# Messages of a graph layer in unrolled steps of eight tiles, with Q rows of 32-node spans beside the edge weight

## The diff under test

A step has eight tiles, 98 steps are written out without loops, and there are four slots of eight tiles. Each pair of tiles has a span of 32 nodes that begins at its lowest target: SyncE loads the span's 32 Q rows (now float32 in HBM) into partitions 96 to 127 of `w_q`, under the 96 rows of the edge weight, and VectorE writes the one-hot rows of the span under the edge features in `u_hot`, so that one product a tile gives both terms. Sums go by node modulo 128 into one bank a step and are added by VectorE, under two masks, to two blocks of `seg` in SBUF. Edges outside their span or their step's 128 nodes are masked out and go through a rest path after the steps, which visits at least once. The tables for this are made in the setup and in the first graph layer. Slots and one-hot tiles lie in the room of the last five blocks of `counts`, which are loaded again after the stage.

```diff
-STEP_TILES = 4
+STEP_TILES = 8
 STEP = STEP_TILES * P
 STEPS = TILES // STEP_TILES
-GROUP = 14
+Q_TILES = 2
+Q_SPANS = STEP_TILES // Q_TILES
+Q_WIDE = P - D
+SLOTS = 4
+FED = 3
...
+            step(nc.vector.tensor_tensor(wide_q[:, :], high_q[:, :], low_q[:, :], ALU.subtract))
+            nc.vector.tensor_scalar(wide_q[:, :], wide_q[:, :], float(Q_WIDE), None, ALU.is_ge)
...
+            def feed(fed, s, lows):
+                sp.dma_start(attr[0:PRODUCTS, fed, :], k.attr_parts[:, bass.ds(s * STEP, STEP)]).then_inc(fed_in[fed], 16)
+                sp.dma_start(dst_rows[D:P, fed, :], k.dst_row[bass.ds(s, 1), :, :].rearrange("a c e -> (a c) e").unsqueeze(1)
+                             .broadcast_to([COPIES, Q_WIDE // COPIES, STEP])).then_inc(fed_in[fed], 16)
+                for n, low in enumerate(lows):
+                    sp.dma_start(w_q[D:P, fed, n, :], k.q_rows[bass.ds(low, Q_WIDE), :]).then_inc(fed_in[fed], 16)
+            sp.wait_ge(pool_made, 1)
+            for s in range(STEPS):
+                lows = [sp.value_load(k.lows[0:1, s, n:n + 1], min_val=0, max_val=NP - Q_WIDE) for n in range(Q_SPANS)]
+                if s >= FED:
+                    sp.wait_ge(z_done, s - FED + 1)
+                feed(s % FED, s, lows)
+            with sp.Fori(0, rest_steps(sp, k)) as n:
+                s, span, more, before = rest_entry(sp, k, n)
+                with sp.Fori(before, before + more + 1) as x:
+                    v = nc.s_assert_within(sp.snap(x - before + span), 0, N_SPANS - 1)
+                    sp.wait_ge(seg_added, x + (STEPS + 1))
+                    feed(0, s, [v * Q_WIDE] * Q_SPANS)
...
+            def gather(slot, j, rows):
+                nc.gpsimd.indirect_dma_start(z[:, slot, j, :], None, k.p_rows, bass.IndirectOffsetOnAxis(rows, 0)) \
+                    .then_inc(rows_in[slot], 16)
+            nc.gpsimd.memset(attr[:, :, :], 1.0).then_inc(pool_made, 1)
             for s in range(STEPS):
                 if s >= SLOTS:
                     pool.wait_ge(squared, s - SLOTS + 1)
-                    pool.wait_ge(summed, s - SLOTS + 1)
+                    pool.wait_ge(seg_done, s - SLOTS + 1)
                 for j in range(STEP_TILES):
                     t = s * STEP_TILES + j
...
+                    gather(s % SLOTS, j, k.rows[:, t:t + 1])
+            with pool.Fori(0, rest_visits(pool, k)) as x:
+                pool.wait_ge(rest_made, x + 1)
+                nc.gpsimd.tensor_tensor(rest_turn[:, :], rest_rows[:, :], rest_rows[:, :], ALU.add).then_inc(pool_made, 1)
+                for j in range(STEP_TILES):
+                    gather(0, j, rest_rows[:, j:j + 1])
...
+            def turned_hot(s, two, fed, uses, nodes):
+                dve.wait_ge(fed_in[fed], FEED * uses)
+                if not isinstance(s, int) or s >= 2:
+                    dve.wait_ge(z_done, s - 1)
+                nc.vector.tensor_tensor(u_hot[D:P, two, :].rearrange("p (n e) -> p n e", n=Q_SPANS),
+                                        dst_rows[D:P, fed, :].rearrange("p (n e) -> p n e", n=Q_SPANS),
+                                        nodes, ALU.is_equal).then_inc(turned, 1)
+            def hots(s, two, places):
+                if not isinstance(s, int) or s >= 2:
+                    dve.wait_ge(seg_done, s - 1)
+                nc.vector.tensor_tensor(hot[:, two, :, :], k.iota_p[:, :].unsqueeze(1).broadcast_to([P, STEP_TILES, P]),
+                                        places.unsqueeze(2).broadcast_to([P, STEP_TILES, P]), ALU.is_equal) \
+                    .then_inc(hot_ready, 1)
+            def add_rows(s, two, slot, uses):
+                dve.wait_ge(z_done, s + 1)
+                dve.wait_ge(rows_in[slot], ROWS * uses)
+                nc.vector.tensor_tensor(halves(z[:, slot, :, :]), ps_z[:, two, :, 0:HALF_BANK], halves(z[:, slot, :, :]),
+                                        ALU.add).then_inc(z_added, 1)
+            def add_squares(s):
+                dve.wait_ge(squared, s + 1)
+                dve.wait_ge(sq_added, s + 1)
+                nc.vector.tensor_tensor(sq_sum[:, :, :], sq_sum[:, :, :], z_sq[:, :, :], ALU.add).then_inc(sq_added, 1)
+            def block_sum(b):
+                return k.seg[:, bass.ds(b, 1), :].rearrange("p a f -> p (a f)")
+            def add_sums(s):
+                b = dve.value_load(k.lows[0:1, s, LOW_BLOCK:LOW_BLOCK + 1], min_val=0, max_val=NB - 1)
+                sums = [block_sum(b + n) for n in range(2)]
+                dve.wait_ge(seg_done, s + 1)
+                dve.wait_ge(seg_added, s + 1)
+                for n in range(2):
+                    added = nc.vector.scalar_tensor_tensor(sums[n], ps_s[:, s % 2, 0:D], k.part_masks[:, n, s:s + 1],
+                                                           sums[n], ALU.mult, ALU.add)
+                added.then_inc(seg_added, 1)
...
+            for s in range(STEPS):
+                add_rows(s, s % 2, s % SLOTS, s // SLOTS + 1)
+                if s:
+                    add_sums(s - 1)
+                if s + 1 < STEPS:
+                    hots(s + 1, (s + 1) % 2, step_places(s + 1))
+                add_squares(s)
+                if s + 2 < STEPS:
+                    turned_hot(s + 2, s % 2, (s + 2) % FED, (s + 2) // FED + 1, step_nodes(s + 2))
+            add_sums(STEPS - 1)
+            with dve.Fori(0, rest_steps(dve, k)) as n:
+                s, span, more, before = rest_entry(dve, k, n)
+                with dve.Fori(before, before + more + 1) as x:
+                    v = nc.s_assert_within(dve.snap(x - before + span), 0, N_SPANS - 1)
+                    tiles = bass.ds(s * STEP_TILES, STEP_TILES)
...
+                    turned_hot(x + STEPS, 0, 0, x + (FED_USES + 1), nodes)
+                    hots(x + STEPS, 0, places)
+                    add_rows(x + STEPS, 0, 0, x + (SLOT_USES + 1))
+                    add_squares(x + STEPS)
+                    mine = block_sum(v >> 2)
+                    dve.wait_ge(seg_done, x + (STEPS + 1))
+                    nc.vector.tensor_tensor(mine, mine, ps_s[:, 0, 0:D], ALU.add) \
+                        .then_inc(seg_added, 1)
...
+            def edge_mlp(s, two):
+                act.wait_ge(u_done, s + 1)
+                if not isinstance(s, int) or s >= 2:
+                    act.wait_ge(z_done, s - 1)
+                nc.scalar.activation(u_hot[0:D, two, :].rearrange("p (h e) -> p h e", h=2), ps_u[:, :, :], ACT.Relu) \
+                    .then_inc(u_ready, 1)
+            def rectified(s, slot):
+                act.wait_ge(z_added, s + 1)
+                nc.scalar.activation(z[:, slot, :, :], z[:, slot, :, :], ACT.Relu).then_inc(z_relu, 1)
+                act.wait_ge(z_relu, s + 1)
+                act.wait_ge(sq_added, s + 1)
+                nc.scalar.activation(z_sq[:, :, :], z[:, slot, :, :], ACT.Square).then_inc(squared, 1)
...
-            def add_zeros(n):
...
+            def edges(s, fed, uses):
+                pe.wait_ge(fed_in[fed], FEED * uses)
+                if not isinstance(s, int) or s:
+                    pe.wait_ge(u_ready, s)
+                for h in range(2):
+                    mm = pe.matmul(ps_u[:, h, :], k.w_edge[:, :], attr[:, fed, h * BANK:(h + 1) * BANK],
+                                   start=True, stop=True)
+                mm.then_inc(u_done, 1)
+            def messages(s, two, fed):
+                pe.wait_ge(u_ready, s + 1)
+                pe.wait_ge(turned, s + 1)
+                if not isinstance(s, int) or s >= 2:
+                    pe.wait_ge(z_added, s - 1)
                 for j in range(STEP_TILES):
+                    at = j % (STEP_TILES // 2) * D
+                    mm = pe.matmul(ps_z[:, two, j // (STEP_TILES // 2), at:at + D], u_hot[:, two, j * P:(j + 1) * P],
+                                   w_q[:, fed, j // Q_TILES, :], start=True, stop=True, skip_group_check=True)
+                mm.then_inc(z_done, 1)
+            def sums(s, two, slot):
+                pe.wait_ge(hot_ready, s + 1)
+                if not isinstance(s, int) or s >= 2:
+                    pe.wait_ge(seg_added, s)
+                pe.wait_ge(z_relu, s + 1)
+                for j in range(STEP_TILES):
+                    mm = pe.matmul(ps_s[:, two, 0:D], hot[:, two, j, :], z[:, slot, j, :], start=j == 0,
+                                   stop=j == STEP_TILES - 1)
+                mm.then_inc(seg_done, 1)
+            edges(0, 0, 1)
+            pe.wait_ge(w_set, 1)
+            messages(0, 0, 0)
+            edges(1, 1, 1)
+            for s in range(STEPS):
+                if s + 1 < STEPS:
+                    messages(s + 1, (s + 1) % 2, (s + 1) % FED)
+                if s + 2 < STEPS:
+                    edges(s + 2, (s + 2) % FED, (s + 2) // FED + 1)
+                sums(s, s % 2, s % SLOTS)
+            with pe.Fori(0, rest_visits(pe, k)) as x:
+                edges(x + STEPS, 0, x + (FED_USES + 1))
+                messages(x + STEPS, 0, 0)
```

(119 more changed lines are left out.)

378 lines of the change are left out of this document (194 added, 184 removed).

## What the kernel has to compute

```python
row, col = edge_index                              # src, dst
edge_feat = mlp(edge_attr, W_edge, ...)            # relu, then batch norm over the edges
message = concatenate([x[row], x[col], edge_feat], axis=1)
message = mlp(message, W_msg, ...)                 # relu, then batch norm over the edges
agg = segment_sum(message, col, num_segments=n)
# targets are drawn as dst = (3125 * uniform ** 2), then sorted
```

## Baseline

| | before |
|---|---|
| timed runs, median | 3164.98 us |
| profiled execution, time / span | 3195.45 us / 3193.7 us |
| mean granted TensorE clock | 0.801 |
| TensorE busy | 2446.3 us (77%) |
| VectorE busy | 1451.4 us (45%) |
| ScalarE busy | 829.0 us (26%) |
| GpSimd busy | 897.1 us (28%) |
| message products and sums in TensorE (L1412, L1420, L1436) | 316.5 + 222.7 + 352.1 us |
| products of zeros (L1393) | 273.5 us |
| gathers (L1276), 784 | 767.6 us, 979 ns each; 653.1 us idle before them |

### Profiler output for the unedited kernel

How to read it: one execution, slowest core, us unless ns; L and a number is a source line. 1 busy time by engine, 2 the same in 40 slices (tenths; PEclk the granted TensorE clock), 3 DMA queues, 4 the chain that set the end, 5 groups by cost and what they waited for, 6 DMA issues and landing times. The chain is left out here.

```text
span 3193.7 us, 70454 instructions
## 1 busy us (share of the span) xinstructions
PE 2446.3 (77%) x18850; PEld 1853.2 (58%) x18851; DVE 1451.4 (45%) x3266; ACT 829.0 (26%) x1637; POOL 897.1 (28%) x1115
## 2 busy tenths in 40 slices
PE   0777777779999994965788778788777777777479
PEld 0333444479999993533555556556556655555357
DVE  4967766654444445453333333333333333333642
ACT  1585566521111111111222222222122212122110
POOL 2311211100000000002555555555544555552000
PEclk9989878779999996976677766776776666767799
DMA  5111111100000033001122112111111111111000
GB/s 172 31 46 44 48 55 54 60 27 2 2 2 2 2 131 143 1 10 31 50 58 56 50 51 55 52 52 51 49 48 47 50 45 48 47 49 29 2 1 16
DMA packets 92732, 141.30 MB, mean 44 GB/s; under 512 B 28596, under 2 KB 70916, under 8 KB 92526
## 3 DMA queue, kind: packets, MB, share of 16 engines
q1 hardware_dynamic: 67438, 100.16, 9.2%
q0 software_dynamic: 25088, 38.59, 5.1%
HBM read 105.31 MB, written 33.35 MB: 43 GB/s over the span
## 5 line engine op out<-in xcount | busy, mean ns | idle before, releaser
L1276 POOL DMA_INDIRECT e_z<-p_rows,rows x784 | 767.6, 979 | 653.1 <-issue 270.4
L844 PE MATMUL ps_hop<-y,counts 128*128 128x192 f16 x6250 | 525.1, 247 | 22.4 <-DVEq L768 11.1
L844 PEld LDWEIGHTS ps_hop<-y,counts 128*128 128x128 f16 x6250 | 520.0, 98 | 27.3 <-DVE y L796 11.3
L1436 PE MATMUL ps_e_seg<-e_z,e_hot 128*128 128x96 f32 x1760 | 352.1, 361 | 238.4 <-DVE e_hot L1309 144.2
L1436 PEld LDWEIGHTS ps_e_seg<-e_z,e_hot 128*128 128x128 f32 x1760 | 328.7, 269 | 346.9 <-issue 339.9
L553 PE MATMUL ps_counts<-hot_w,hot_p 128*128 x1196 | 295.9, 380 | 127.2 <-DVE hot_p L527 78.9
L527 DVE TENSOR_TENSOR hot_w<-iota_w,places_now 128x1600 f16<-128x1600 f16 x300 | 297.1, 990 | 205.7 <-PE ps_counts L553 167.4
L1368 ACT ACTIVATE e_z<-e_z 128x384 f32<-128x384 f32 x196 | 102.4, 523 | 1068.1 <-DVE e_z L1297 829.0
L1412 PE MATMUL ps_e_z<-w_part,e_u 96*128 96x96 f32 x1568 | 316.5, 365 | 4.1 <-issue 3.7
L1412 PEld LDWEIGHTS ps_e_z<-w_part,e_u 96*128 96x128 f32 x1568 | 275.5, 264 | 67.9 <-issue 67.3
L1393 PE MATMUL ps_e_seg<-e_zeros,ident_h 128*128 128x512 f16 x608 | 273.5, 516 | 17.8 <-issue 16.8
(11 more groups left out here) (307 smaller groups left out, 2635.4 us busy)
## 6 DMA issues: line engine op xcount, KB each, us to landing
e_dst_rows<-dst_row SPq DMA_DIRECT2D x196, 128.0 KB
count_rows<-attr_split SPq DMA_DIRECT2D x25, 800.0 KB, 3.7
counts<-count_rows SPq DMA_DIRECT2D x25, 800.0 KB, 6.8
e_z<-p_rows,rows POOLq DMA_INDIRECT x784
attr_parts<-attr_split SPq DMA_DIRECT2D x9, 784.0 KB, 8.9
e_attr<-attr_parts SPq DMA_DIRECT2D x196, 36.0 KB
attr<-attr_parts SPq DMA_DIRECT2D x50, 140.6 KB
dst_row<-counts SPq DMA_DIRECT2D x16, 196.0 KB
```

The source lines that it names most:

```text
L844: mm = pe.matmul(ps[:, r, 0:2 * D], k.counts[:, m, b, :], y[:, odd, b, :], start=b == 0, stop=b == NB - 1)
L1276: nc.gpsimd.indirect_dma_start(z[:, s % SLOTS, j, :], None, k.p_rows, bass.IndirectOffsetOnAxis(k.rows[:, t:t + 1], 0)) \
L1436: mm = pe.matmul(to, hot[:, j, :], z[:, q % SLOTS, j, :], start=False, stop=False, skip_group_check=True)
```

## Timing with the edit

New time over old: 0.930, so faster.

The kernel after takes 2941.61 us, the median of four runs (2938.06 to 2946.53 us); before it was 3164.43 us over four runs. The ratio is 0.930, with a 95% interval of 0.928 to 0.932: 223 us less.

The account below looks back on a forecast made before the run. GpSimd's 784 gathers were to bound the message stage: 980 or 1004 us, plus 10 us last chain and 25 us rest path, about 1035 us, 425 us less than 1460; predicted total 2750 us, range 2705 to 2850 us.

Parts of the forecast that it names:

- the gathers come to set the stage: Message stage: GpSimd becomes the bound at 980 us for 784 gathers, one every 1.25 us, with TensorE and VectorE under it.
- The work of TensorE per step: Message stage, per eight tiles: four sets of products at 1.6 us and two edge products of 0.53 us, 7.5 us.
- VectorE: near 6 us forecast: Message stage, per eight-tile step: two comparisons of twice 0.69 us, two additions of about 1.1 us, two short sums.
- The rest path as one dummy visit with eight gathers: After the 98 steps: one dummy visit, because sorted edges fill the 32-node spans densely; 25 us.
- 10 + 25: End of the message stage: some 10 us for the last step's chain and 25 us for the rest path.
- preparation and setup about cancel: Outside the message stage: a shorter preparation and a longer setup about cancel.
- TensorE's step at the lower clock: Message stage: TensorE's eight-tile step takes 9.4 us with 2.0 us a set, under the 10.0 us of eight gathers.
- 425 us less: Message stage: falls from some 1460 us to about 1035 us.
- The step that failed: Message stage: GpSimd's gathers become the bound, 980 us in all, or 1004 us at the mean gather length.
- four slots leave 30 us for a slot's return: Message stage: four slots leave some 30 us for a slot's return, with other engines under 10.0 us a step.
- The forecast's way to slower: Message stage: engines serialize through late feeds, register loads or mutual waits; 16 us a step, total near 3290 us; slower 0.03.

## Afterwards

### Why the time fell, but by 223 us and not 415

**The main cause of the gain.** Before, the stage went at TensorE's round, 7.2 us per four tiles (a stretch of 1421 us from first to last gather). With one gather in four left, the old kernel's stretch was 1463 us, with TensorE busy 89% of a window in it; that run's edit also lengthened TensorE's Q products by 157 us, so about 115 us of the old stretch may have hung on the gathers (an estimate). The change removed the loops around visits, the zero products and two of every three passes over Q, and made eight tiles a step; what each of these gave was not measured apart. With one gather a step left, the new kernel's stretch is 568 us, 5.8 us per eight tiles, 40% of the old one. With all eight gathers it is 1176 us: the gathers, and no longer TensorE's work, set the stage. That is the 245 us that the stretch lost in the traces; the stage began 15 us earlier, and from its last gather to its end it is 2 us longer than before.

**Right.** That the gathers come to set the stage, as the run with one gather a step shows, though not by GpSimd's own pace. The work of TensorE per step: forecast 7.5 to 9.4 us, in the trace 7.3 us busy. VectorE: near 6 us forecast, 4.7 us in the trace (355.19 us over some 75 steps). The rest path as one dummy visit with eight gathers: so it was, and from the last main gather to the end of the stage it was 41 us where 10 + 25 were forecast. That preparation and setup about cancel: 15 us earlier, and the part behind the stage unchanged within 2 us. Two sums of the forecast are off without bearing on the outcome: TensorE's step at the lower clock is 9.1 us by the terms that it names (4 x 2.0 + 2 x 0.53), not 9.4, and 425 us less than 3165 is 2740, not 2750.

**The step that failed** is "So GpSimd becomes the bound: 980 us, or 1004 us at the mean gather length". It took the pace of unhindered gathers, 0.95 + 0.30 us, for the pace of the whole stage, on the ground that the other engines' work fits under ten microseconds and four slots leave 30 us for a slot's return. A gather costs 1.50 us: 784 x 1.245 = 976, plus 94 us because it is longer (1.065 in the mean, 0.945 unhindered), plus 105 us of waits for slots (340.6 us of idle less 784 x 0.30), together the 1176. The work did fit; the round of the other engines beside the gathers did not. The stage so came to 1217 us where 1035 were forecast, and that is the miss: the two traces differ by 257 us rather than by some 425, and the timed medians by 223, as the profiled execution before was 31 us over its own median.

**The first part, longer gathers,** lies beside VectorE. 158 of the 784 gathers end 0.82 us after a VectorE instruction that was running when they began, and are longer by that: the comparison of target rows (62 gathers, 52 us more in sum), the comparison that makes the one-hot tiles of the sums (89, 37 us) or the addition of squares (7, 4 us). Gathers that began with none of these three running took 0.946 us but for one early gather, beside VectorE's additions from PSUM too. The Trainium skill, SBUF — State Buffer, section "SBUF: two separate sides", says that a VectorE instruction with two inputs in SBUF takes a port pair from a GpSimd instruction that reads SBUF, the loser waiting for the whole instruction. The trace agrees for these three instructions, which all have two inputs in SBUF; the other way round it shows no wait, as a comparison that began during a gather took the same 1.21 to 1.22 us as any other.

**The second part, waits for slots, is what takes the first one's place.** With the squares and target rows mostly left out, gathers fell to 1.010 us and the stretch stayed at 1180 us, the waits having grown by as much. Slots come back late although no engine is full: the signals that TensorE's finished products give come a median of about 4 us late and 5.6 to 7.4 us in the mean, up to 36 us. In one step the sums ended at 1992.56 us, the next message products at 1994.85 and edge products at 1995.41, and their signals are recorded at 2012.77, 2016.38 and 2016.42; VectorE goes on 0.13 us after the first of these and ScalarE 0.02 us after the last. Three such signals follow one another in a step (edge products, messages, sums); at their means that is some 20 us (an estimate) of the 30 us that four slots were to give. With one gather a step the delay is 0.01 us, and 5.8 us a step are reached. In all eight kernels with the new steps and 784 gathers the mean delay is 5.5 to 8.8 us and the stretch 1155 to 1180 us.

**What it is not.** Fixed feeds without SyncE's register loads gave 1165 us for the stretch; TensorE's steps in a loop 1180; gathers of half the bytes or of half the rows 1180 each; a quarter of the sums 1155. The stretches in which TensorE or SyncE goes on by one instruction each 0.70 us account for little, taken one by one: a quarter of the sums ended them on TensorE, fixed feeds on SyncE, and the mean delay of the signals stayed at 5.7 to 7.2 us; both at once were not ended. With TensorE's steps in a loop the 16 KB instruction packets in the stretch fell from 26 to 7 and the stretch moved by 4 us. The Trainium skill, Runtime: NRT & Kernel Launch, section "Instruction fetch mechanics", says that straight code is fetched ahead in blocks and this is mostly hidden; the run with the loop agrees. The granted clock isn't it either: in 1600 to 2500 us it was 0.51 with a quarter of the sums, lower than 0.60 after, and the stretch was shorter.

**The forecast's way to slower** named late feeds and engines that wait for each other in turn, at 16 us a step. Waiting in turn came about, at 12.0 us a step, by late signals rather than by late feeds.

**Open.** What in issuing gathers holds the signals and the instructions of the other engines back. The runs show that it goes with the number of gathers, and that bytes, rows, SyncE's loads, the loop and TensorE's work don't remove it. Whether the signals are late or the products themselves end late can't be told, as their ends are modelled. Nor is it told whether the recording has a part in it: records of signals go missing in these stretches (29 of 98 of ScalarE's squares were found after, 92 with one gather a step), and every run has its span and clock recorded. A feed of the rows by another engine's queue was not tried, nor a VectorE without any of the three instructions that lengthen gathers. One gather a step also gives TensorE fewer waits and a higher granted clock, 0.88, so the 568 us are a lower bound for the other engines' round rather than a measure of the delay alone.

### What to carry to other kernels

Take an engine's pace from a stretch with its neighbours at work, not from an unhindered burst: 1.25 us a gather in the burst was 1.50 us over the stage. Before an engine is named as the next bound, take its work away in both kernels, and see that the edit puts nothing in its place: here gathers were half of the stretch after, while the run of the old kernel left open up to some 115 of 1421 us, as a stated bound had slowed its TensorE. Where two delays feed one chain, removing one of them proves nothing about its size: 43 us less of gathers came back as 48 us of gaps. And compare delays by their mean: with half the rows gathered the median delay of the edge products' signals fell from 4.2 to 1.0 us, while the mean stayed (6.6 and 6.8), and so did the stretch (1176 and 1180).

### What the runs showed of the hardware beside this

- Signals of TensorE that come late, by the modelled ends, while gathers are issued back to back: median about 4 us, mean 5.6 to 7.4, up to 36, against 0.01 us with one gather a step. ScalarE's and VectorE's stayed at 0.01 us in the median.
- A gather that begins while VectorE is in an instruction with two inputs in SBUF ends 0.82 us after that instruction, if not later by its own length (158 gathers, up to 2.00 us long); one that begins before it keeps its 0.946 us.
- A gather's length hardly goes with its size: half the rows took it from 1.065 to 1.038 us in the mean (unhindered, from 0.946 to 0.904), half the bytes to 1.063.
- A bound stated on register loads by a runtime assertion, in an earlier stage, lengthened that stage by about 300 us; the same bound by masking the value cost about 25 us.
